# Two runs of warm-up products between attention 1 and the router left out

## The edit

Of the products that nobody reads, two runs are left out: 28 between the last transposes of attention 1 and the turning of the quantized row, and 24 between the output product and the turning of the normalized row. All else, the five products inside `turned_int8` and the six behind the router's transposes among it, stays.

```diff
             attention(1, beside_layer_1)
-            keep_warm(28, 3)
             turned_int8(3, 5, 3)
             product(bank(6, D), xqT, l1w[:, KC * D:2 * KC * D], D).then_inc(sem("o1_ps"), 1)
-            keep_warm(24, 3)
 
 
             pe.wait_ge(sem("xn_m"), 1)
```

## The computation

```python
q, k, v = ...                                    # 16 heads of 16
attn = softmax(q @ k.T / 4 + mask)
o = attn @ v                                     # (B, N, 256)
s = max(max(abs(o)) / 127, 1e-8)                 # per token
x = x + tanh(g_xattn[1]) * ((round(o / s) @ qw.T) * (s * sw) + bo)   # int8 output product

hs = layernorm(x)
scores = sigmoid(hs @ gate_weight.T)             # router, 16 experts
comb = 2.5 * normalized scores of the 6 chosen experts of 2 of 4 groups
y = sum(comb[:, e] * ((silu(hs @ gate[e].T) * (hs @ up[e].T)) @ down[e].T) for e in range(16))
y = y + the shared expert
x = x + tanh(g_ffn[1]) * y
```

## Baseline

| what | value |
|---|---|
| time, median of 3 runs | 109.76 us (109.67 to 110.21) |
| the profiled execution's own time | 110.67 us |
| its span (core 2, slowest) | 109.0 us |
| spans of cores 0 to 7 | 108.4, 107.8, 109.0, 107.7, 108.6, 108.1, 108.1, 106.7 us |
| mean granted TensorE clock of cores 0 to 7 | 0.947, 0.946, 0.946, 0.948, 0.948, 0.949, 1.000, 1.000 |
| TensorE busy, core 2 | 96.3 us (88%) |
| VectorE, ScalarE, GpSimd busy, core 2 | 78.2, 72.1, 61.0 us |
| granted clock, core 2: up to 77.0 us; 81.3 us to the end | 1.00; 0.81 |

### Profiler output for the unedited kernel

How to read it: one execution, slowest core, us unless ns; L and a number is a source line. 1 busy time by engine, 2 the same in 40 slices (tenths; PEclk the granted TensorE clock), 3 DMA queues, 4 the chain that set the end, 5 groups by cost and what they waited for, 6 DMA issues and landing times.

```text
span 109.0 us, 2397 instructions; the slowest of 8 cores (106.7 to 109.0 us)
## 1 busy us (share of the span) xinstructions
PE 96.3 (88%) x859; PEld 83.0 (76%) x859; DVE 78.2 (72%) x241; ACT 72.1 (66%) x141; POOL 61.0 (56%) x71
## 2 busy tenths in 40 slices
PE   6968899689699999988869879999999999999990
PEld 6946879567478867777857657768989999999890
DVE  5811778899984969885589867468999854869231
ACT  1313567899999867679698989875759877233210
POOL 6022590320775699851999970662079999990000
PEclk9999999999999999999999999999988888888888
DMA  1699975999999999999940000000000000000001
GB/s 52 120 296 311 313 248 222 321 353 389 324 306 322 348 342 336 303 304 304 316 159 0 0 3 6 0 0 0 0 0 0 6 0 0 0 0 0 0 9 48
DMA packets 4044, 16.51 MB, mean 152 GB/s; under 512 B 960, under 2 KB 1344, under 8 KB 2752
## 3 DMA queue, kind: packets, MB, share of 16 engines
q1 hardware_dynamic: 3600, 15.70, 44.1%
q10 hardware_dynamic: 432, 0.66, 2.2%
HBM read 16.22 MB, written 0.13 MB: 150 GB/s over the span
## 4 chain that ended last, share of the span: by engine, by line
PE 52%; DVE 28%; DMA 7%; ACT 5%; issue 5%; SPq 1%; DVEq 0%; ACTq 0%
PE ps L1252 28%; PE ps L1004 7%; DMA w_all<-in_q_w 7%; PE ps L987 4%; DVE nmin L729 3%; PE ps L981 3%; DVE pT L722 3%; DVE masked_s L736 2%; PE ps L1080 2%; ACT probs L527 2%; PE ps L1039 2%; PE ps L1069 2%; DVE pT L834 1%; PE ps L1011 1%; DVE small L837 1%
## 5 line engine op out<-in xcount | busy, mean ns | idle before, releaser
L369 POOL TENSOR_TENSOR moe_lo<-moe,moe_hi 128x704 fp32r<-128x704 f32 (+2 forms) x10 | 17.4, 1758 | 9.4 <-DVE small L958 5.5
L1011 PE MATMUL ps<-zeros 128*128 128x128 bf16 x240 | 18.0, 233 | 1.1 <-DVE zeros L642 1.1
L1011 PEld LDWEIGHTS ps<-zeros 128*128 128x128 bf16 x240 | 16.4, 106 | 1.6 <-DVE zeros L642 1.1
L1080 PE MATMUL ps<-ident,probs 128*128 128x128 f32 x64 | 10.0, 282 | 2.9 <-ACT probs L527 2.7
L1080 PEld LDWEIGHTS ps<-ident,probs 128*128 128x128 f32 x64 | 7.0, 142 | 5.2 <-ACT probs L527 2.8
L615 ACT CAST it_hi<-ps 128x384 fp32r<-128x384 f32 (+1 forms) x8 | 3.5, 452 | 8.9 <-PE ps L1004 8.9
L334 POOL TENSOR_SCALAR ffn_raw<-ffn_raw,small 128x2048 f32<-128x2048 f32 x3 | 5.9, 1974 | 6.2 <-DVE small L716 6.2
L1252 PE MATMUL ps<-moe_lo,x_hi 128*128 128x352 f32 x32 | 8.4, 346 | 0.0
L987 PE MATMUL ps<-w_all,ctxT 128*128 128x256 f32 x32 | 7.8, 382 | 0.5 <-DMA w_all<-in_k_w 0.5
L722 DVE COPY pT<-ps 128x512 f32<-128x512 f32 x11 | 7.6, 687 | 0.7 <-PE ps L1080 0.7
L434 ACT ACT_TABLE_LOAD x5 | 6.4, 1283 | 2.3 <-issue 2.2
(11 more groups left out here) (229 smaller groups left out, 268.6 us busy)
## 6 DMA issues: line engine op xcount, KB each, us to landing
moe<-in_moe SPq DMA_DIRECT2D x4, 1088.0 KB, 20.4
ffn_raw<-in_moe SPq DMA_DIRECT2D x2, 1088.0 KB, 8.9
moe<-in_moe SPq DMA_DIRECT2D x2, 960.0 KB, 22.0
w_all<-in_moe SPq DMA_DIRECT2D x1, 1088.0 KB, 12.9
ffn_raw<-in_ffn_g SPq DMA_DIRECT2D x1, 1024.0 KB, 10.2
ffn_raw<-in_ffn_u SPq DMA_DIRECT2D x1, 1024.0 KB, 13.6
ffn_raw<-in_ffn_d SPq DMA_DIRECT2D x1, 1024.0 KB, 18.7
wide<-in_wide SPq DMA_DIRECT2D x1, 640.0 KB, 16.1
```

Of the source, the lines that this page charges most:

```text
L369: ins = g.tensor_tensor(moe_lo[j][n], moe_raw[j][n], moe_hi[j][n], ALU.subtract)
L1011: m.matmul(bank(b, P), zeros[:, :], zeros[:, :], start=True, stop=True)
L1080: ins = m.transpose(ps[:, LAST_HEAD_BANK if last_head else PT_BANK + p % 2, n * P:(n + 1) * P], probs[:, (p % 3) * 512 + n * P:(p % 3) * 5 ...
```

## A guess before measuring

The prediction took TensorE's chain of expert products, slowed by a clock fall on the slowest core, to bound the kernel: 109.8 + 1.8 (half speed) + 0.2 (router) - 0.2 (slack) = 111.6 us, within 109.5 to 112.9.

## On the chip

The edit cost 2.2% of the run time.

The changed kernel takes 112.52 us (median of 4 runs, 112.39 to 112.83); the kernel before took 109.75 us beside it. The ratio is 1.022, with a 95% interval of 1.019 to 1.025: it became slower by some 2.8 us.

A forecast was written before the change was run, and what follows sets the result against it.

The forecast's parts named there:

- The runs hold up no real work: Before the first transposes and the normalized row's: TensorE waits for VectorE, so leaving the products out saves at most some 0.05 us.
- The clock falls: Near the router: the granted clock falls to its lower level, 1.2 GHz, on at least some cores; one core is enough.
- the quietness of the whole stretch of both gaps: From 66.54 to 71.07 us, TensorE would be busy for only 1.27 of 4.53 us, 28%, so the clock should fall.
- The comparison with a stretch of 2 us: The trace's quietest 2 us had TensorE 1.12 us busy, 56%, at clock 1.00; the new stretch is half as busy.
- What half speed costs: Expert products behind the router, 4.40 us without a gap: about 1.8 us of work at half speed costs 1.8 us more.
- 0.2 us for the router: At the router: its transposes and logits on the slower clock add perhaps another 0.2 us, an estimate.
- How the loss reaches the end: Behind the router: TensorE is the chain, its 4.40 us of expert products gapless, so about 1.8 us lost there counts.
- The allowance of 0.2 us for slack: On other engines: slack takes some 0.2 us of the loss back, as the profiled core has little; an estimate.
- The way to the other side: Fillers and transposes hold the clock; the later fall to 0.81 on six cores comes later: about 109.4 us, no separate chance.
- The sum: Whole kernel: 109.8 + 1.8 + 0.2 - 0.2 = 111.6 us, within 109.5 to 112.9; slower with a chance of 0.64.

## Review

### Why the prediction was right in its direction and cause, short in its size, and wrong in the path of the loss

**The main cause.** Without the two runs of warm-up products TensorE is idle for 1.63 and 1.43 us with little work between, and the granted clock falls from 1.00 to 0.50, from 2.4 to 1.2 GHz, for 7 to 10 us on all eight cores. The router's products and the first expert products are done at half speed. VectorE waits 2.2 us for the shared expert's products in the midst of the router's choice, the router's weights are 2.6 us late (13.84 us after the turning of the quantized row, 11.27 on a core of the kernel before at full clock), and everything behind them takes the 28.3 us that it took before. The time went from 109.75 to 112.52 us. With only the second run, of 24, left out, the cores of one execution differed: one that kept the clock took 39.5 us from that turning to the end, one with the clock low for 3 us took 40.3, and one with 7 us 41.4. That the clock is the cause is shown there. That the loss came by way of VectorE's wait is shown by moving one line, so that VectorE computes the shared expert's row behind the router's choice and has no slow products to wait for there. With both runs left out and that row moved, the clock was as low as ever, and seven cores took 40.25 to 40.46 us from that turning to the end, the eighth 40.96; with both runs in and the row moved, a core at full clock took 40.25. So the low clock cost 0.0 to 0.2 us, on one core 0.7, where with the row in its old place it cost 1.3 to 2.7 us (40.85 to 42.24 against 39.57). TensorE's own lateness doesn't explain it: on the same core it reached the shared expert's row 12.25 us after the turning with the row moved and 12.06 without the move, and the end came 1.2 us sooner.

**The runs hold up no real work.** Right. Both with and without them the transposes start 0.04 us after the row they need, so leaving them out gave nothing.

**The clock falls.** Right, and more than forecast: "at least some cores" was all eight. The reason given was the quietness of the whole stretch of both gaps, and that part doesn't hold. TensorE was busy for 1.78 of 4.80 us there on core 5, but the clock fell at about 68.5 us, at the end of the first gap, and on four of the eight cores it fell before the second had begun. The comparison with a stretch of 2 us that had 1.12 us busy at full clock, taken for the quietest, was weak too: core 2 of the kernel before had a quieter one, with 0.90 us busy, and kept the clock (length, TensorE busy first, clock third from the end):

```profile
20.00:22.00 2.00, 0.90 (x9) 0.72 (x8) 2.00 (x5) 1.63 (x5) 1.18 (x2) 1.00 0.99 332
```

So that the clock would fall was forecast rightly, and in part by luck. With only one of the two runs left out five cores of eight fell as well, with TensorE idle for only 1.4 or 1.6 us at a stretch, though for the most part for some 3 us instead of 7 to 10. That a single gap is harmless was a forecast of mine that fell. With both runs at half length no core of the profiled execution fell. In the Trainium skill, the page "TensorE: Matmul & The Clock Gate", section "Part 1: The HAM clock gate", puts it so: "the default state is throttled, and activity releases the throttle". The traces agree: 0.50 after the gaps, and 1.00 again only after the expert products had kept TensorE busy for several microseconds.

**What half speed costs.** This is the term that was mis-sized. It was put at 1.8 us for products at half speed, which means 3.6 us at the low clock, plus 0.2 us for the router. On core 5 the stretch from the turning of the quantized row to the turning of the shared expert's row took 12.06 us, against 8.50: 3.56 us. The first twenty expert products alone took 6.83 instead of 4.40 us. The low clock lasted from about 68.5 to 78.6 us there, some 10 us, and on the other cores 7 or 10. The 0.2 us for the router's transposes and logits held: with the row moved, the router's weights came 10.91 us after the turning on core 5 with the low clock, and after 10.71 on a core with the full one.

**How the loss reaches the end.** Here the prediction had the wrong path. It took TensorE's chain of products, which runs without a gap in the profiled core before, for the only one. But that core had a clock of 0.81 through the experts, which made TensorE the last to finish; on a core of the same execution at full clock the chain already went through GpSimd's splits, 12.56 us of them right behind the router's weights. At full clock the path goes through the router's weights and the splits on GpSimd and VectorE, and TensorE has slack behind its first block: with both runs left out and the row moved, it made good 2.36 us of the 3.75 us by which it was late on core 5. With only the first run, of 28, left out, two cores at full clock later on were 1.0 us late there and lost nothing. The weights have none: at full clock it is 28.3 us from them to the end, whatever the clock did earlier. The allowance of 0.2 us for slack was wrong for both. So 3.56 us lost on TensorE became 2.59 on the slowest core, where 2.0 less 0.2 had been forecast; two errors, a fall too short and the slack too small, partly cancelled, and that the sum came so near is luck to that extent.

**The way to the other side.** It was that the clock holds, and that the fall to 0.81 comes later. The clock didn't hold. But 0.81 appeared on no core in the profiled execution of the changed kernel. In that the idea had a true core. On one chip 20 of 22 executions of the kernel before had cores with a mean clock of 0.948 or less, and there none of ten executions with both runs left out and the row moved had one under 0.952. That didn't lower the measured time, as the four executions of the kernel before beside it took 109.67 to 110.21 us, like seven on another chip (109.66 to 110.09) in which no core's mean clock was under 0.997. The profiled one, 110.67 us, was some 0.9 us above the median, and cores with 0.81 took 29.3 to 29.4 us behind the router's weights instead of 28.3.

**The sum.** 111.6 us was forecast, within 109.5 to 112.9, and 112.52 was measured: inside, 0.9 us above the middle.

### What to carry to other kernels

Products that nobody reads can be worth their place: two runs that cost nothing held up the clock for the router and the first experts, and without them the kernel lost 2.8 us, though the gaps together were only 3.1 us. To size such a loss, follow not only TensorE but every engine that waits for a result made in the slow stretch; here the costly one was a wait of VectorE for products that its next steps didn't need. And look whether the profiled execution is a usual one: an engine that seems to have no slack may only have none in that execution.

### What the runs showed of the hardware

- A gap of 1.6 us, in a stretch that is otherwise mostly busy, took TensorE's clock to half on five of eight cores in one execution and not on the other three, and a gap of 1.4 us did the same in another. A gap of 2.8 us did so on six of eight.
- The fall came within the gap on some cores and up to 2.0 us behind it on others, when TensorE was busy again. The cost of one and the same program thus differs from core to core.
- Once low, it stayed low for some 3 us on most cores where one gap stood, for 7 on three of them, and for 7 to 10 us where both did, although TensorE was busy throughout the last 6 of these on core 5 of the changed kernel.
- A third level, 0.81, appears through the experts on some cores and costs 1.0 to 1.1 us of 28.3, and up to 2.0 us where the clock had been at 0.50 before. The page "TensorE: Matmul & The Clock Gate" of the Trainium skill, section "Seeing it yourself", tells of a peak-current limiter at 13/16 of the clock that takes "the whole die". The level agrees (0.81 in the stretches); that it takes all of a die doesn't: in the profiled execution of the kernel before, cores 4 and 5 had it and cores 6 and 7 of the same die kept 1.000. In the profiled executions of the changed kernel no core had it, though all eight ran expert products at full clock for some 30 us. What sets it off isn't settled here.
